# Attention plus quantised feed-forward: another row layout in DRAM, the bias turned on TensorE, 256 instead of 304 split columns

## The edit

Four things change together. (1) Rows of a batch are laid over the partitions as (t p) instead of (p t): a partition reads and writes two pieces of 1 KB in DRAM instead of one of 2 KB, in the loads of `x_in` and `xr` and both stores to `out`; the turned copy of x is laid out to match. (2) `bias_st` is filled by a matmul of `bias_row` with the identity and a ScalarE copy out of PSUM instead of by a DMA transpose. (3) PART goes from 304 to 256. (4) In attention GpSimd works out the row scales of x one step later, and SP issues their store at the end of its step.

```diff
-    PART = 304
+    PART = 256
...
+        biast_p = bank[3][:, 512 - P:512]
...
-                def turn_bias(b, slot):
-                    after(sp, u_ps, (b - 2) * T)
-                    after(sp, bias_turned, b * 8)
-                    sp.dma_start(bias_st[:, slot:slot + 1, :], bias_row[:, bass.ds(b, 2), :, :].rearrange("p b t n -> p (b t n)"),
-                                 transpose=True).then_inc(bias_turned, 16)
...
-                        sp.dma_start(x_in[:, q, :, :], x[b].rearrange("(p t) n -> p t n", p=P)).then_inc(x_loaded[q], 16)
+                        sp.dma_start(x_in[:, q, :, :], x[b].rearrange("(t p) n -> p t n", p=P)).then_inc(x_loaded[q], 16)
                     b = i + 3
-                    if live(b, NB) and not (isinstance(i, int) and i <= -1):
-                        store_r(b, q)
...
-                        sp.dma_start(xr[:, r, :, :], x[b].rearrange("(p t) n -> p t n", p=P)).then_inc(xr_loaded[r], 16)
+                        sp.dma_start(xr[:, r, :, :], x[b].rearrange("(t p) n -> p t n", p=P)).then_inc(xr_loaded[r], 16)
...
-                        sp.dma_start(out[b].rearrange("(p t) n -> p t n", p=P), xr[:, r, :, :]).then_inc(x1_stored[r], 16)
+                        sp.dma_start(out[b].rearrange("(t p) n -> p t n", p=P), xr[:, r, :, :]).then_inc(x1_stored[r], 16)
+                    b = i + 3
+                    if live(b, NB) and not (isinstance(i, int) and i <= -1):
+                        store_r(b, q)
...
-                    if n % 2 == 0 and live(j + 4, NB):
-                        turn_bias(j + 4, n // 2)
...
-                    b = i + 4
+                    b = i + 3
                     if live(b, NB):
                         pool.wait_ge(x_ssq, b * T + T)
-                        pool.tensor_tensor(x_var[:, p, :], x_dev[:, p, :], inv_d3[:, :], ALU.mult).then_inc(r_chain, 1)
+                        pool.tensor_tensor(x_var[:, q, :], x_dev[:, q, :], inv_d3[:, :], ALU.mult).then_inc(r_chain, 1)
...
-                    pool.dma_start(out[b].rearrange("(p t) n -> p t n", p=P), res[:, r, :, :],
+                    pool.dma_start(out[b].rearrange("(t p) n -> p t n", p=P), res[:, r, :, :],
                                    accum_op=ALU.add).then_inc(stored[r], 16)
...
+                def bias_turned(b, p):
+                    act.wait_ge(bt_ps, b + 2)
+                    after(act, u_ps, (b - 2) * T)
+                    act.activation(bias_st[:, p, :], biast_p, ACT.Copy).then_inc(bt_done, 2)
...
+                    if isinstance(j, int) and j == 0:
+                        bias_turned(2, 1)
+                    if n % 2 == 0 and live(j + 2, NB) and not (isinstance(j, int) and j == 0):
+                        if live(b, NB):
+                            act.wait_ge(y2_ps, b * T + 2)
+                        bias_turned(j + 2, n // 2 ^ 1)
...
-                        if n % 2 == 0:
-                            pe.wait_ge(bias_turned, b * 8 + 16)
+                        pe.wait_ge(bt_done, b + 2 - n % 2)
...
+                def turn_bias(b):
+                    after(pe, bt_done, b)
+                    pe.matmul(biast_p, bias_row[:, bass.ds(b, 2), :, :].rearrange("p b t n -> p (b t n)"), ident_b[:, :],
+                              start=True, stop=True).then_inc(bt_ps, 2)
...
+                    if n % 2 == 1 and live(j + 3, NB):
+                        if live(j - 5, NB):
+                            pe.wait_ge(out_done, (j - 5) * T + T)
+                        turn_bias(j + 3)
...
-    tiles = a["x"].reshape(nb, P, rows // P, d).transpose(0, 2, 1, 3).reshape(nb, rows, d)
-    a["x_t"] = tiles.transpose(0, 2, 1).reshape(nb, d // P, P, rows).transpose(0, 2, 1, 3)
+    a["x_t"] = a["x"].transpose(0, 2, 1).reshape(nb, d // P, P, rows).transpose(0, 2, 1, 3)
```

More of the change, by code:

```diff
@@ L249, in xattn_ffn @@
         split_chain = sem("split_chain")
-        bias_turned = sem("bias_turned")
+        bt_ps = sem("bt_ps")
+        bt_done = sem("bt_done")
         u_ps = sem("u_ps")
@@ L380, in load_gains @@
                         sp.dma_start(dst[:, :], src.rearrange("(a n) -> a n", a=1).to_broadcast([P, F])).then_inc(gains_loaded, 16)
-                def turn_bias(b, slot):
-                    after(sp, u_ps, (b - 2) * T)
-                    after(sp, bias_turned, b * 8)
-                    sp.dma_start(bias_st[:, slot:slot + 1, :], bias_row[:, bass.ds(b, 2), :, :].rearrange("p b t n -> p (b t n)"),
-                                 transpose=True).then_inc(bias_turned, 16)
[L388 to L398, removed]
+                aside = {0: load_last, 1: load_rows, W_STEP - 1: load_bias, W_STEP + 9: store_bias, W_STEP + 13: place_bias, NB - 1: load_gains}
                 aside.update({W_STEP + n: (lambda n=n: load_weight(n)) for n in range(8)})
@@ L459, in ffn @@
                         sp.dma_start(g_t[:, b % 4, t, :, :], nq[:, p, t, :], transpose=True).then_inc(g_turned[p], 16)
-                    if n % 2 == 0 and live(j + 4, NB):
-                        turn_bias(j + 4, n // 2)
[L463 to L468, removed]
+                steps(sp, 2, NB - 2, FFN_L0, NB - 4, ffn, 4)
                 def store_last(b, t, count):
                     sp.wait_ge(last_out, count)
-                    sp.dma_start(out[b].rearrange("(p t) n -> p t n", p=P)[:, t, :], xr[:, b % 4, t, :]).then_inc(last_stored, 16)
+                    sp.dma_start(out[b].rearrange("(t p) n -> p t n", p=P)[:, t, :], xr[:, b % 4, t, :]).then_inc(last_stored, 16)
                 for n, b in enumerate((NB - 2, NB - 1)):
@@ L585, in attn @@
                         scale_rows(b, q)
-                    b = i + 4
+                    b = i + 3
                     if live(b, NB):
                         pool.wait_ge(x_ssq, b * T + T)
-                        pool.tensor_tensor(x_var[:, p, :], x_dev[:, p, :], inv_d3[:, :], ALU.mult).then_inc(r_chain, 1)
+                        pool.tensor_tensor(x_var[:, q, :], x_dev[:, q, :], inv_d3[:, :], ALU.mult).then_inc(r_chain, 1)
                         pool.wait_ge(r_chain, b * 2 + 1)
-                        pool.tensor_tensor(x_ve[:, p, :], x_var[:, p, :], eps_t[:, :], ALU.add).then_inc(r_chain, 1)
+                        pool.tensor_tensor(x_ve[:, q, :], x_var[:, q, :], eps_t[:, :], ALU.add).then_inc(r_chain, 1)
                         pool.wait_ge(r_chain, b * 2 + 2)
-                        after(pool, r_stored[p], (b - p) * 8 - 16 * (1 - p))
+                        after(pool, r_stored[q], (b - q) * 8 - 16 * (1 - q))
                         if isinstance(b, int) and b == 2:
                             pool.wait_ge(r_spread, 1)
-                        pool.tensor_tensor(x_r[:, p, :], x_ve[:, p, :], neg_half[:, 0:T], ALU.pow).then_inc(r_done, 1)
+                        pool.tensor_tensor(x_r[:, q, :], x_ve[:, q, :], neg_half[:, 0:T], ALU.pow).then_inc(r_done, 1)
                     if isinstance(i, int) and i in weight_steps:
@@ L1130, in attn @@
                                            bias=x_sum[:, p, t:t + 1], accum_out=x_dev[:, p, t:t + 1]).then_inc(x_ssq, 1)
+                    if isinstance(i, int) and i == NB - 1:
+                        bias_turned(0, 0)
                     if live(i, NB) and not (isinstance(i, int) and i == 0):
@@ L1229, in _ @@
                     act.wait_ge(late_sum, r + 1)
-                    act.dma_start(out[b].rearrange("(p t) n -> p t n", p=P), xr[:, r, :, :]).then_inc(last_stored, 16)
+                    act.dma_start(out[b].rearrange("(t p) n -> p t n", p=P), xr[:, r, :, :]).then_inc(last_stored, 16)
             @block.tensor
@@ L1323, in rows_down @@
                         pe.wait_ge(w2_summed, 1)
+                        pe.wait_ge(bt_done, 8)
                     pe.wait_ge(g_turned[r % 2], 16 * (b - r % 2) + 32)
@@ L1387, in turn_minima @@
                     pe.wait_ge(v_done, left(b + 2))
+                    if isinstance(b, int) and b == NB - 1:
+                        pe.wait_ge(bt_done, 2)
                     pe.wait_ge(max_done, b + 1)
@@ L1481, in attn @@
                     if isinstance(i, int) and i == NB - 1:
+                        pe.wait_ge(split_chain, 5)
                         pe.wait_ge(w2_summed, 1)
+                        turn_bias(0)
                     if live(i - 2, NB):
@@ L1516, in attn @@
                         pe.wait_ge(bias_load, 16 * HC)
-                        pe.wait_ge(bias_turned, 16)
+                        pe.wait_ge(bt_done, 2)
                         pe.wait_ge(turned[0], 16)
@@ L1527, in _ @@
                 project(NB - 2, 0)
+                pe.wait_ge(split_chain, 10)
+                turn_bias(2)
                 pe.wait_ge(x1_done, NB - 1)
@@ L1537, in all_rows @@
                         pe.wait_ge(turned[r], NB * 4)
+                    pe.wait_ge(split_chain, 15)
                 steps(pe, 4, NB, FFN_L0, FFN_L1, ffn, 4, {FFN_L0 - 1: all_rows})
```

## What the kernel has to compute

```python
# x (64, 256, 256) f32, ctx_768 (64, 120, 192) f32, 8 heads, hidden size 1024
def attention(q, kv):             # softmax((q Wq)(kv Wk)^T / sqrt(32)) (kv Wv) Wo + bo, by head
def act_quant_fake(x):            # 127 / max|row|, rounded, clipped, scaled back
def weight_quant_fake(w):         # 1 / mean|w|, rounded to -1, 0, 1, scaled back
def bitlinear(x, w, b): return act_quant_fake(x) @ weight_quant_fake(w).T + b
x = x + attention(layernorm(x), ctx_768)
h = layernorm(layernorm(x), g1, b1n)
h = gelu(bitlinear(h, w1, b1))
x = x + bitlinear(layernorm(h, g2, b2n), w2, b2)
```

## Where the time went without the edit

| | before |
|---|---|
| median of 3 runs | 1011.03 us |
| the profiled execution's own time / its span | 1012.12 us / 1010.4 us |
| PE, DVE, ACT, POOL busy, share of the span | 92%, 90%, 92%, 78% |
| attention stage / feed-forward stage, us of the span | about 0 to 580 / 580 to 1010 |
| DMA, mean share of 16 engines | 0.72 in 200 to 400 us, 0.80 in 700 to 900 us |
| POOL waiting for ACT in 700 to 900 us | 2.8 us, 16 times |

### One profiled run, no edit

The page is one execution under the profiler, slowest core; times in us unless marked ns, Lnnn a source line. Parts: engine busy times, 40 slices in busy tenths (PEclk is TensorE's granted clock), DMA queues, the critical chain, the costliest instruction groups (busy, mean ns, idle before and its releaser), DMA issues.

```text
span 1010.4 us, 26145 instructions
## 1 busy us (share of the span) xinstructions
PE 926.0 (92%) x7519; PEld 568.6 (56%) x7552; DVE 906.2 (90%) x1193; ACT 932.4 (92%) x2642; POOL 783.4 (78%) x1188
## 2 busy tenths in 40 slices
PE   9999999999999999999999888888888888888887
PEld 7666666666666666666666533344444444444435
DVE  3688888888888888888888899999999999999997
ACT  5789999999999999999998789999999999999996
POOL 2476666787667666677767588999999999999996
PEclk9999999999999999999999969999999999999999
DMA  5668887777786666666586425878878777777785
GB/s 154 166 183 191 182 181 160 167 171 156 154 167 170 172 168 169 171 164 167 159 162 146 114 64 83 127 132 126 126 126 126 126 126 126 126 126 126 127 127 94
DMA packets 243888, 146.74 MB, mean 145 GB/s; under 512 B 183896, under 2 KB 201816, under 8 KB 243824
## 3 DMA queue, kind: packets, MB, share of 16 engines
q1 hardware_dynamic: 234176, 129.03, 58.5%
q0 software_dynamic: 8640, 15.73, 12.2%
q10 hardware_dynamic: 1008, 1.18, 0.3%
HBM read 71.36 MB, written 33.63 MB: 104 GB/s over the span
## 4 chain that ended last, share of the span: by engine, by line
PE 56%; POOL 17%; issue 14%; DVE 6%; ACT 5%; POOLq 1%; DMA 0%; ACTq 0%; DVEq 0%
PE banks L1460 11%; PE banks L1446 10%; POOL nq L624 7%; PE banks L1362 6%; PE banks L1417 6%; PE banks L1406 5%; PE banks L1437 4%; POOL out L615 3%; POOL g_rq L652 3%; PE banks L1427 3%; POOL gn_high L641 2%; PE banks L1395 2%; PE banks L1431 2%; PE banks L1287 2%; DVE gn_low L877 1%
## 5 line engine op out<-in xcount | busy, mean ns | idle before, releaser
L1287 PE MATMUL banks<-w_t,h_t 128*128 128x512 bf16 x472 | 126.4, 388 | 70.3 <-DVE gn_low L877 34.9
L791 DVE TRANSPOSE_TENSOR_REDUCE nm_part<-banks 128x64 f16<-128x2048 f32 x64 | 147.6, 2307 | 0.9 <-PE banks L1362 0.7
L1083 ACT ACTIVATE probs<-banks 120x512 f32<-120x512 f32 x256 | 132.3, 602 | 14.9 <-PE banks L1395 11.4
L1144 ACT ACTIVATE g_dev<-banks,g_sum 128x1024 bf16<-128x1024 f32 x128 | 144.0, 1125 | 0.0
L1138 ACT ACTIVATE banks<-banks,h_dq 128x1024 f32<-128x1024 f32 x128 | 140.3, 1096 | 3.8 <-PE banks L1292 3.7
L1460 PE MATMUL banks<-wo_sb,o_t 128*128 128x256 f32 x512 | 135.2, 399 | 1.9 <-DVE xr L797 1.3
L1316 PE MATMUL banks<-w_t,g_t 128*128 128x256 bf16 x1024 | 133.6, 274 | 1.8 <-ACT g_t L1164 1.8
L1316 PEld LDWEIGHTS banks<-w_t,g_t 128*128 128x128 f16 x1024 | 90.2, 98 | 61.4 <-issue 51.5
L1446 PE MATMUL banks<-xt,wq_c 128*128 128x256 f32 x512 | 121.5, 380 | 0.0
L1287 PEld LDWEIGHTS banks<-w_t,h_t 128*128 (+1 forms) x504 | 48.0, 98 | 121.2 <-issue 90.6
L1460 PEld LDWEIGHTS banks<-wo_sb,o_t 128*128 128x128 f32 x512 | 87.1, 190 | 37.5 <-ACT log_sum L1072 25.4
(11 more groups left out here) (177 smaller groups left out, 2516.5 us busy)
## 6 DMA issues: line engine op xcount, KB each, us to landing
x_in<-in_x SPq DMA_DIRECT2D x64, 256.0 KB, 3.7
xt<-in_x_t SPq DMA_DIRECT2D x64, 256.0 KB, 5.1
xr<-in_x SPq DMA_DIRECT2D x64, 256.0 KB, 5.1
out<-xr SPq DMA_DIRECT2D x64, 256.0 KB, 5.3
out<-h POOLq DMA_DIRECT2D x60, 256.0 KB, 4.9
ctx_t<-in_ctx_t SPq DMA_DIRECT2D x64, 128.0 KB, 4.8
r_bc<-r_rows SPq DMA_DIRECT2D x61, 128.0 KB, 4.8
w_raw<-in_w_t SPq DMA_DIRECT2D x8, 256.0 KB, 5.4
```

The costliest lines, as they stand in the source:

```text
L791: dve.tensor_reduce(nm_part[:, :, 0:C * RB], blocks_p, AX.X, ALU.max, negate=True, apply_transpose=True).then_inc(max_done, 1)
L1083: act.activation(probs[:, p, j, :, :], sc_p[0:KV, j, :, :], ACT.Exp, scale=SCALE).then_inc(probs_done, 1)
L1144: act.activation(g_dev[:, t, :], u_p[t], ACT.Square, scale=-float(F), bias=g_sum[:, p, t:t + 1], accum_out=g_ssq[:, p, t:t + 1]).then_inc( ...
L1287: pe.matmul(u_p[t][:, cols], h_t[:, b, t * C + c, :], w1_t[:, c, cols], start=(c == 0), stop=False, skip_group_check=True)
```

## On the chip

The kernel now needs 0.61% more time.

The changed kernel took 1013.94 us (median of 7 runs, 1013.26 to 1020.55) beside 1010.93 us for the kernel before (median of 7, 1009.67 to 1012.12). The ratio of 1.0061, 95% interval 1.0044 to 1.008, rests on the means of all runs on record, 1016.96 us in 32 runs of the changed kernel (1013.26 to 1020.81, median 1016.8) and 1010.73 us in the 7 before: slower, by 6.2 us. Its profiled execution took 1016.79 us, span 1015.1 us. In a later session the same two kernels stood further apart, 1037.5 against 1013.66 us (ratio 1.0229, 1.0189 to 1.0268).

What follows compares the result with a forecast made beforehand. TensorE was taken to bound attention and VectorE, with ScalarE as full, the feed-forward. VectorE's +6.0 us and 2 us for GpSimd's store and coupling, on the kernel before's 1010.93 us, gave 1019 us, range 1014 to 1032.

Steps and rivals of the forecast that it cites:

- that attention gives nothing: Attention, TensorE-bound: smaller DRAM pieces and later row-scale store fall on queues and GpSimd with room; nothing beyond a few tenths.
- 2 us for coupling: Feed-forward: 2 us added for GpSimd's longer store issue, staying level with VectorE, and for tighter coupling.
- VectorE's wider part: Feed-forward centring, 720 to 768 columns: 0.10 us a batch on a gapless engine, about 61 batches, +6.0 us.
- the strongest way to the other side: Feed-forward: rows hide slack, GpSimd's freed 0.2 us and shorter part chain set the period; near 1008 us, faster 0.05.
- GpSimd's store: Feed-forward store of 256 pieces instead of 128: issue of 940 ns grows by 0.3 to 0.4 us, GpSimd level with VectorE.
- a doubling: Feed-forward: GpSimd's store issue doubles and GpSimd binds, some +32 us, near 1049 us; one chance in ten.
- ScalarE, a shorter part against one more bias copy: Feed-forward: part saves 0.11 us a batch, bias copy adds at most 0.24; at most +0.13 net, not on top of VectorE.
- The hand-over between the stages: Between attention and feed-forward: the only place where the attention side might change the span, by a few tenths of a us.

## Looking back

### Why the prediction was right, and what it missed

The prediction was 1019 us, 1014 to 1032, slower with a chance of 0.89. The kernel was slower by 0.61% (0.44 to 0.80%), 6.2 us by the means of all runs. The main cause in that measurement is the one that the prediction gave 6 of its 8 us: VectorE, which has no gap in the feed-forward, centres 768 instead of 720 columns, and that stretch became 4.9 us longer. One step failed, that attention gives nothing. It cost nothing in the first session; in a later one the whole loss was 2.29%, nearly four times the first, and 1037.5 us lies above the predicted range. That the forecast came close in the first session is in part luck: its 2 us for coupling did not show, and in the first pair of profiles a hand-over 3.0 us longer was cancelled by an attention stage 1.1 us and an end 2.1 us shorter, none of them in its sum. That pair is 4.7 us apart; the rest of the 6.2 us is not placed.

**VectorE's wider part: right, and the main cause of the first measurement.** The prediction gave VectorE 48 more columns a tile at 1.02 ns each, 0.10 us a batch on an engine without gaps (63 tiles in 200 us are 6.35 us a batch, not its 6.33; the sum does not use it). The centring rose from 961 to 1010 ns, the steady feed-forward from 6.34 to 6.44 us a batch, the stretch from its first to its last row maximum by 4.9 us (397.4 to 402.3 us). The split alone, put into the kernel before, took 1018.12 us against 1013.27, with 6.43 us a batch. That also answers the strongest way to the other side, that back-to-back rows hide slack and the kernel gets faster: it did not.

**What the split pays for: half seen.** Read alone, 256 columns look like a plain loss. With 304 put back into the changed kernel the feed-forward took 6.57 us a batch, not 6.34. The (t p) layout alone, put into the kernel before, made GpSimd the bound, at 6.56 us a batch and 1025.98 us against 1013.27; the bias turned on TensorE alone made ScalarE the bound, at 6.44 us and 1018.08 us. Worked back from these, VectorE had 6.34 us of work a batch, ScalarE about 6.30 (6.44 less half a bias copy of 0.28) and GpSimd about 6.25 (6.56 less the 0.31 that its store takes longer); the last two are estimates. So a part of the change that adds more than about 0.1 us to any of them shows in the time. The split takes work from the two that had been given more, and gives it to the third.

**GpSimd's store: right in size, its room misread.** The prediction let the issue grow by 0.3 to 0.4 us for twice the pieces and gave one chance in ten to a doubling. It went from 940 to 1254 ns, and GpSimd kept up with VectorE at 256 columns. But the room of about 0.40 us a batch that the prediction read from GpSimd's idle time was not there: with the layout alone 0.31 us more of issue lengthened the batch by 0.21 us, which leaves room for 0.10. At 256 columns the shorter gain, 766 instead of 827 ns a tile, gave back 0.12 us a batch. The price of a doubling was also summed wrongly: 32 us on top of 1011 make 1043 us, and 1049 adds VectorE's 6 us to a period that GpSimd would have set alone. The 2 us that were added for coupling between the engines were too much: the changed kernel's 6.44 us and the 6.43 us of the split alone differ by 0.01 us, under 1 us in 60 batches. The Trainium skill, page "DMA: Bandwidth & Descriptors", section "Anatomy of one DMA — SWDGE (gpsimd) path", calls descriptor generation small and variable and says that one can emit many descriptors before the added cost shows. Here 128 more pieces a store showed as 0.31 us, and with the layout alone they cost 0.21 us a batch; the measurement decides. The Trainium skill's page "Perfetto Trace Analysis", section "DMA Instruction — SWDGE (GPSIMD)", says that the profiled interval of such an instruction is the making of descriptors and not the movement of data; the trace agrees, with 1.25 us in GpSimd's row and 4.8 us from issue to landing.

**ScalarE, a shorter part against one more bias copy: right.** Its part shrank less than supposed (536 to 511 ns, not 482), the bias copy cost 278 ns in every second batch, and it was busy 198.90 of 200 us, no longer full.

**The failed step: "nothing from attention".** The change works out the row scales of x one step later in attention and stores them at the end of SP's step. The prediction held that the later store of the row scales falls on queues and GpSimd, which have room. The room of the engines was there; the room of the path was not. A row scale goes from GpSimd to DRAM by a 1 KB store and comes back, spread over all partitions, by a load that has to wait for the store to land; one step later in the pipeline, and issued behind 512 KB of other transfers, the store has less than a step of about 8.8 us left, 5.2 us in the changed kernel's first profile where it had 11.9. In the first session the changed kernel's VectorE waited 0.2 us for the loaded scales and attention ended no later. In the later one it waited 26.1 us from 90 to 500 us, TensorE was busy 393.75 of these 410 us instead of the 408.23 that it has with the early scales, and the kernel took 1037.5 against 1013.66 us. With the late scales alone the kernel before took 1037.35 us, and the 1 KB store took 7.4 us to land (median) where four kernels with the early scales had 5.7 to 5.9 us; with the early scales put back the changed kernel took 1017.5 us. So the late scales cost nothing in the first session and 20 to 24 us in the later one. The transfers were slower in the later runs: with the same attention code and early scales, 256 KB of the turned x took 6.1 us to land instead of 5.1, and the row scales' store 5.7 instead of 5.0. That this decides between nothing and 20 us fits the waits and was not tried by itself; what makes the transfers slower was not found, and whether the first session used the same chip isn't known. The Trainium skill's page "DMA: Bandwidth & Descriptors", in the section named above, fits about 2.0 us plus the time of the bytes to one DMA of GpSimd; this store, issued by SP among transfers that kept the DMA engines busy 0.72 of the time or more, took 5.0 to 7.4 us for 1 KB, and here the measurement decides.

**Two smaller misses.** The hand-over between the stages was given a few tenths; in the changed kernel's first profile it was 3.0 us longer. TensorE was granted 0.86 of full speed there from 560 to 580 us, that is, in part the lower level of 1.2 GHz, after it had waited 0.53 us for the turned bias and 0.91 us for VectorE. The same 16 small matmuls (start and duration in us), in that profile and in that of the changed kernel with the early scales:

```profile
576.70 1.94 PE L1421 MATMUL banks<-probs,ones 120*32 120x256 f32 x16
```

```profile
578.94 1.07 PE L1420 MATMUL banks<-probs,ones 120*32 120x256 f32 x16
```

From the first multiplication of the next stage ahead of these rows to the output projection behind them TensorE took 8.1 us instead of 4.9, so the lower clock is where the 3 us went. Why it fell there is open: with the bias turned the same way four other profiles had a hand-over of 25.8 to 26.0 us, as before, and the one with the early scales had waits of 0.38 and 0.92 us at the same places. The mean granted clock of the whole kernel varies from run to run of the changed kernel: the 14 runs at 0.994 or more took 1015.8 us on average, the 12 at 0.991 or less 1018.4 us. And the end was not considered: from VectorE's last instruction to the end of the span all four kernels with the (p t) layout took 4.4 to 4.8 us, all five profiles with (t p) 2.2 to 2.8 us. That gives back about 2 us, and the layout alone has it too, with 2.2 us. The last stores of SP go tile by tile, and a tile is one connected block of DRAM only in the (t p) layout; whether that is the reason is not shown, and the median landing time of these four stores, 2.6 us in the kernel before and 2.8 us in the changed one, does not speak for it.

### What to carry to other kernels

When several engines are full to within 2%, a change has to be summed for each of them: little more than 0.1 us a batch added to any one is a new bound, and a parameter that shifts work between them, here the split, can cost 0.09 us a batch in one kernel and save 0.13 us in another. An engine's idle time in a row is not yet its room: that is seen when work is added to it. A producer whose result travels through DRAM needs its slack counted from the issue of the store to the use of the loaded value, with landing times taken at the slow end, not from the room of the engines. A path that costs nothing in one session can cost 2% in the next when it has no slack left, so the wait of the consumer in the profile, and that of the issuing queue, are to be read even where the time looks fine.

### What the runs showed of the hardware

- A store issued by GpSimd with 256 pieces of 1 KB kept it for 1.25 us against 0.94 us for 128 pieces of 2 KB.
- A store of 1 KB issued by SP took 5.0 us (median) from issue to landing in the kernel before; in the later sessions it took 5.7 to 5.9 us in four kernels, and 7.4 us when it was issued a step later, right behind a 256 KB load and a 256 KB store of the same engine.
- Identical attention code had the 256 KB loads of the turned x landed in 5.1 us (median) in one session and 6.1 us in another, with TensorE busy 409 of 410 us in both: slower transfers alone cost nothing there.
- The changed kernel's own profile of the first session had SP waiting for the row scales' store without harm to VectorE (90 to 500 us; us in total, times, longest); the sign stood in the trace before it cost anything. In the later session the same two waits came to 65.0 and 56.5 us. First session:

```profile
SPq L403 <- DMA r_rows<-x_r: 21.9, 14, 3.0
SPq L404 <- DMA r_rows<-x_r: 16.2, 18, 1.7
```
